# First attention of a two-layer Perceiver block: sum raw context rows, then apply the value matrix

## The chip, the cores and the metric

The kernel runs on one core of a Trainium2 chip. Its time is the device time of one execution in microseconds. A core has five engines with instruction queues of their own: TensorE (PE in the profile; PEld is its loading of weights), VectorE (DVE), ScalarE (ACT), GpSimd (POOL) and SyncE (SP, which here only issues transfers). They meet through semaphores. TensorE writes to eight PSUM banks of 128 partitions by 512 float32 values.

## The reference

Thirty-two batches of 64 latent rows of 256 values pass two layers. Everything is float32. The part that the change rewrites is the first cross-attention:

```
q = (layernorm(x) @ W_q)      8 heads of 64        (x: 32 x 64 x 256)
k = ctx @ W_k;  v = ctx @ W_v  8 heads of 64       (ctx: 32 x 256 x 192)
attn = softmax(mask(q k^T / 8));  out = attn v;  x = x + out @ W_o + b_o
```

After it come a self-attention over the 64 rows of a batch with 16 heads and a latent of 64, a ternary quantised feed-forward that is scaled by the largest absolute value over all rows, a second cross-attention (16 heads of 16) over the same context, a gated attention unit, and a routed layer of 160 experts of which each row takes 8.

## The kernel before

A **tile** is two batches, 128 rows; there are 16. The program has three stages, with a barrier after the first: phase 1 (both attentions of the first layer and the normalised rows), phase 2 (quantised layer, second cross-attention, gated unit, router), and the experts. The barrier is needed, as the quantised layer wants the largest value over all tiles.

The order of the instructions on each engine is fixed when the program is built. Every piece of work is a generator that emits some instructions and then yields a due time; `weave` (line 149) always takes up the piece that is due first, and each tile starts one `period` later than the one before. The due times only set the order: nothing waits for them on the chip. So each engine executes one list in order, and an instruction that waits for a semaphore holds up all behind it. `Turns.wait` and `Turns.done` count a named event of a tile on a semaphore of the engine that ends it.

Phase 1 per tile. The context comes by one transfer transposed (`cT`, 192 features down, 512 context rows across). `keys` makes four blocks of keys for two heads each, a product with the first 128 features (L1164) and one with the last 64 (L1169), in banks 0 to 3; ACT moves them out (L1178). `values` makes four blocks of values in the same way (L1188, L1193), again in banks 0 to 3, and ACT and DVE move two each (L1202). `queries` normalises the rows (stats on DVE, the power on POOL at L1140, L1220), transposes them (L1234) and multiplies by W_q (L1246) in bank 4. `attend` makes the scores (L1302), `unit` masks and reduces them on DVE (L1261), exponentiates on ACT with the row sums (L1269), and transposes the result on PE (L1282) through banks 4 and 5. `gather` multiplies the transposed weights with the values (L1320, 32 products of 64 x 64), divides by the sums (L1327), transposes (L1333), multiplies by W_o (L1344), and adds the residual (L1349). `latent`, `half` and `project` are the self-attention of a tile, from the stats of the sum through L1362 (normalised rows), L1367 (their transpose), L1381 to L1398 (projections), L1431 (scores), L1455, L1480 to the output product L1500 in banks 6 and 7.

Phase 2 per tile. `stage_c` clips (L322), transposes (L327), multiplies by the ternary matrix (L336), normalises (L351), transposes (L359) and makes the queries (L370), all in bank 6, and ACT writes them out in four pieces (L379, `qx`). `scores`, `softmax` and `mix` are the second attention (L394, L403, L409, L421, L454, L462) and its output product L482 in banks 0 to 5. `stage_e` is the gated unit: L492 adds the residual, L505 ends the normalisation, then L515, L525, L529, L551, L565, L587, L600 in banks 6 and 7. `stage_f` is the router. `keys_values` (L180 to L206) prepares the next tile's keys and values.

## Time and profile before

| | us |
|---|---|
| median of three runs | 1498.84 |
| all runs | 1498.4, 1498.84, 4469.35 |
| profiled execution | 1497.19 |
| its span in the trace | 1495.9 |

PE is busy for 88% of the span, DVE for 67%, ACT for 43%, POOL for 42%. On PE's record phase 1 lasts from 10 us to 503 us and phase 2 to about 1045 us; the experts take the rest. A busy PE row merges neighbouring products of one line; since the ends of products are modelled and overlap, the time that a group costs the queue is the distance from its start to the start of the next row. In the rows a float32 product appears as two records, a transpose as one.

### The profile page before, as it was taken

How to read it: one execution, taken by the hardware profiler on the slowest of the kernel's cores; microseconds unless marked ns; L12 is line 12 of the kernel's file. 1: busy time of each engine (PE TensorE's matmuls, PEld its weight loads, DVE VectorE, ACT ScalarE, POOL GpSimd, SP SyncE). 2: the span in 40 equal slices, each digit the busy share in tenths (PEclk: the TensorE clock that was granted, in tenths of full speed). 3: DMA queues.
4: the chain of work that ended last, by engine and by line, in shares of the span. 5: the costliest groups of instructions: out<-in, count | busy, mean ns of one | idle time of the engine just before them, and what ended most of it. 6: DMA issues, size and time to landing. Idle time of an engine off the chain costs nothing. (4 is left out here: it accounts for less than half of the span.)

```text
span 1495.9 us, 32549 instructions
## 1 busy us (share of the span) xinstructions
PE 1317.9 (88%) x10661; PEld 983.8 (66%) x10661; DVE 1004.3 (67%) x2889; ACT 641.1 (43%) x1926; POOL 624.1 (42%) x797
## 2 busy tenths in 40 slices
PE   4999999999998698888888888886899898899936
PEld 2666666666665466656666666665788888798825
DVE  2576666766766367777777777775587777766536
ACT  2435544544544265656665655662222222143200
POOL 0010010011010015566555555554577777777730
PEclk8999999999999699999999999998999999999969
DMA  9434342442400001111121111104699999988857
GB/s 308 139 114 143 102 151 93 140 156 90 149 30 1 28 19 49 49 56 64 57 66 49 49 52 64 60 35 137 212 351 309 312 303 300 311 290 280 265 223 321
DMA packets 153244, 221.57 MB, mean 148 GB/s; under 512 B 23757, under 2 KB 111084, under 8 KB 151032
## 3 DMA queue, kind: packets, MB, share of 16 engines
q1 hardware_dynamic: 51672, 97.24, 20.0%
q10 hardware_dynamic: 81536, 87.55, 17.6%
q0 software_dynamic: 19872, 34.71, 6.4%
q8 instruction: 89, 1.46, 0.4%
q14 instruction: 75, 0.61, 0.1%
HBM read 161.16 MB, written 99.61 MB: 174 GB/s over the span
## 5 line engine op out<-in xcount | busy, mean ns | idle before, releaser
L900 POOL DMA_INDIRECT y_d<-y,xg x286 | 279.5, 977 | 97.3 <-issue 59.8
L893 PE MATMUL bank<-pTC,ex 128*128 128x256 f32 x572 | 178.5, 394 | 25.9 <-DVE y L897 24.3
L887 ACT ACTIVATE ex<-bank 128x128 f32<-128x128 f32 x286 | 79.4, 278 | 275.0 <-PE bank L883 257.7
L883 PEld LDWEIGHTS bank<-ex,pTC 128*128 128x128 f32 x1144 | 175.0, 194 | 17.4 <-DMA pTC<-in_wexp 1.8
L883 PE MATMUL bank<-ex,pTC 128*128 128x128 f32 x1144 | 177.1, 278 | 0.4 <-DVE ex L875 0.2
L897 DVE COPY y<-bank 128x256 f32<-128x256 f32 x286 | 121.0, 423 | 83.2 <-DMA y_d<-y,xg 69.4
L710 POOL DMA_INDIRECT xs_d<-xw,slot_id x128 | 131.4, 1027 | 42.1 <-issue 36.8
L875 DVE COPY ex<-bank 128x256 f32<-128x256 f32 x286 | 119.5, 418 | 23.3 <-PE bank L871 22.1
L409 ACT ACTIVATE ex<-bank,nmC 128x256 f32<-128x256 f32 x256 | 120.4, 494 | 17.2 <-DVE nmC L403 15.4
L871 PE MATMUL bank<-ident,xg 128*128 128x128 f32 x572 | 110.8, 276 | 6.4 <-DMA xg<-xs_d 6.4
L893 PEld LDWEIGHTS bank<-pTC,ex 128*128 128x128 f32 x572 | 87.3, 193 | 38.6 <-ACT ex L887 21.1
L1471 POOL COPY recxB<-recB 128x128 f32<-128x128 f32 x32 | 8.4, 291 | 239.5 <-DVE recB L1466 239.5
L403 DVE TENSOR_REDUCE nmC<-bank 128x2 f32<-128x512 f32 x128 | 86.0, 685 | 17.2 <-PE bank L394 16.7
L421 PE MATMUL bank<-ident,ex 128*128 128x128 f32 x512 | 74.9, 280 | 17.6 <-ACT ex L409 13.5
L421 PEld LDWEIGHTS bank<-ident,ex 128*128 128x128 f32 x512 | 57.6, 142 | 38.0 <-ACT ex L409 22.2
L871 PEld LDWEIGHTS bank<-ident,xg 128*128 128x128 f32 x572 | 73.4, 144 | 6.8 <-DMA xg<-xs_d 6.8
L1164 PE MATMUL bank<-cT,wk0a 128*128 128x512 f32 x128 | 60.7, 619 | 10.3 <-DMA cT<-in_ctx 10.3
L316 POOL TENSOR_TENSOR stE<-stE,small 128x1 f32<-128x1 f32 x32 | 20.9, 652 | 111.4 <-DVE stE L313 111.4
L1269 ACT ACTIVATE sm<-sm,nm 128x256 f32<-128x256 f32 x128 | 63.8, 507 | 4.6 <-DVE nm L1261 4.4
L1188 PE MATMUL bank<-wv0a,cT 128*128 128x512 f32 x128 | 61.8, 605 | 0.0
L1140 POOL TENSOR_TENSOR stA<-stA,small 128x1 f32<-128x1 f32 x16 | 8.8, 549 | 121.7 <-DVE stA L1137 121.7
L1140 POOL TENSOR_TENSOR stB<-stB,small 128x1 f32<-128x1 f32 x32 | 20.3, 633 | 90.0 <-DVE stB L1137 90.0
(303 smaller groups left out, 2952.0 us busy)
## 6 DMA issues: line engine op xcount, KB each, us to landing
pTC<-in_wexp SPq DMA_DIRECT2D x286, 256.0 KB
xs_d<-zeros ACTq DMA_DIRECT2D x16, 2448.0 KB, 10.4
xg<-xs_d ACTq DMA_DIRECT2D x143, 272.0 KB, 4.9
cT<-in_ctx SPq DMA_DIRECT2D x32, 512.0 KB, 3.8
xg<-y_d SPq DMA_DIRECT2D x6, 1024.0 KB, 12.3
y_d<-y,xg POOLq DMA_INDIRECT x286
ex<-y_d SPq DMA_DIRECT2D x3, 1024.0 KB, 15.5
pTC<-y_d SPq DMA_DIRECT2D x3, 1024.0 KB, 10.2
```

The source lines that it names most:

```text
L403: D.done(i, "dve", dve.tensor_reduce(nm[:, u, :], bank[hp][:, :].rearrange("p (b n) -> p b n", b=2), AX.X, ALU.max, negate=True), f"m{u}")
L409: last = act.activation(ex[:, u, 256 * b:256 * b + 256], bank[hp][:, 256 * b:256 * b + 256], ACT.Exp, bias=nm[:, u, b:b + 1], accum_out=su ...
L421: last = pe.transpose(bk[:, q * P:(q + 1) * P], ex[:, u, q * P:(q + 1) * P], ident[:, :])
L710: pool.indirect_dma_start(out=xs_d, out_offset=bass.IndirectOffsetOnAxis(ap=slot_id[z][:, k:k + 1], axis=0), in_=xw[z][:, k, :], in_offset ...
L871: last = pe.transpose(bk[:, c * P:(c + 1) * P], xg[:, d % DOUBLES, b % 2, c * P:(c + 1) * P], ident[:, :])
L875: T.done("dve", dve.tensor_copy(xgT[z][:, :, :], bk[:, 0:2 * P].rearrange("p (c n) -> p c n", c=2)))
L883: last = pe.matmul(bk[:, 0:P], w[z][:, c * P:(c + 1) * P], xgT[z][:, c, :], start=(c == 0), stop=(c == 1))
L887: U.done("act", act.activation(h[z][:, :], bk[:, 0:P], ACT.Silu))
L893: D.done("pe", pe.matmul(bk[:, 0:DIM], h[z][:, :], w[z][:, DIM:2 * DIM], start=True, stop=True))
L897: D.done("dve", dve.tensor_copy(y[:, z, :], bk[:, 0:DIM]))
L900: pool.indirect_dma_start(out=y_d, out_offset=bass.IndirectOffsetOnAxis(ap=who, axis=0), in_=y[:, z, :], in_offset=None, bounds_check=last ...
L1269: last = act.activation(sm[:, j, n, :], sm[:, j, n, :], ACT.Exp, bias=nm[:, h:h + 1], scale=-1.0, accum_out=sums[:, h:h + 1])
```

## The change

Attention weights times values are `attn (ctx W_v)`, which equals `(attn ctx) W_v`. The new kernel computes the second form. It no longer makes values in phase 1. It loads the context a second time in its natural layout (`cN`, 512 context rows down, 192 features across, 384 KB a tile), multiplies the transposed weights with it (`blend`), and applies W_v head by head to the result. Since the sums now must be divided out earlier, each pair of heads is scaled on POOL before its transpose. The output needs no transpose any more. Keys use banks 0 and 1 alone, in two turns. In phase 2, `stage_c` works in bank 4 instead of 6, and `qx` has two buffers. All due times and both periods are new numbers.

The diff, cut to what is spoken of (a line of three dots marks what is left out):

```
@@ phase2, stage_c
...
             C.wait(pe, "xq", i)
-            E.wait(pe, "x5", i - 2)
+            C.wait(pe, "qx", i - 1)
+            D.wait(pe, "norm", i - 2)
             for c in range(2):
-                last = pe.transpose(bank[6][:, c * P:(c + 1) * P], xq[:, c * P:(c + 1) * P], ident[:, :])
+                last = pe.transpose(bank[4][:, c * P:(c + 1) * P], xq[:, c * P:(c + 1) * P], ident[:, :])
...
             C.wait(act, "q", i)
-            D.wait(act, "s1", i - 1)
+            D.wait(act, "s1", i - 2)
...
-                    last = act.activation(qx[:, m, :, h, :], src, ACT.Identity, bias=qb[:, m, h:h + 1], scale=qs[:, h:h + 1])
+                    last = act.activation(qx[z][:, m, :, h, :], src, ACT.Identity, bias=qb[:, m, h:h + 1], scale=qs[:, h:h + 1])
@@ phase2, softmax
...
             elif u == 0:
                 D.wait(pe, "norm", i - 1)
+                C.wait(pe, "qx", min(i + 1, TILES - 1))
@@ phase2, stage_e
...
             E.wait(pe, "xn", j)
-            C.wait(pe, "qx", j + 1 if j + 1 < TILES else j)
@@ phase2
-        period = 42.90
+        period = 67.32
...
-            parts += [(i * period, stage_c(i)), (i * period + 24.00, mix(i)), (i * period + 46.00, stage_e(i)), (i * period + 64.00, stage_f(i))]
+            parts += [(i * period - 15.00, stage_c(i)), (i * period + 24.00, mix(i)), (i * period + 46.00, stage_e(i)), (i * period + 64.00, stage_f(i))]
@@ phase1
+        for p in range(2):
+            pool.memset(high[p][:, :, :, :], 0.0).then_inc(s_setup, 1)
...
         def keys(i):
             z = i % 2
-            yield -287.91
-            K.wait(sp, "v3", i - 2)
+            yield 9.08
+            K.wait(sp, "k3", i - 2)
             sp.dma_start(cT[z][:, :, :], a["ctx2"][i]).then_inc(s_ctx[z], 16)
+            A.wait(sp, ("low0", "low1"), i - 2)
+            sp.dma_start(cN[z][:, :, :], a["ctxn"][i]).then_inc(s_nat[z], 16)
...
                 for m in (2 * p, 2 * p + 1):
-                    if m == 2 * p:
-                        K.wait(pe, f"v{m}e", i - 1)
-                        K.wait(pe, f"v{m + 1}e", i - 1)
-                    pe.matmul(bank[m][:, :], wka[:, m * P:(m + 1) * P], cT[z][:, 0, :], start=True, stop=False)
-            for p in range(2):
-                yield (15.24, -17.35)[p]
+                    if p == 0:
+                        A.wait(pe, f"t{m}", i - 1)
+                    else:
+                        K.wait(pe, f"k{m - 2}e", i)
+                    pe.matmul(bank[m % 2][:, :], wka[:, m * P:(m + 1) * P], cT[z][:, 0, :], start=True, stop=False)
+                yield (-162.62, -147.58)[p]
...
-        def values(i):
-        def values_out(i):
...
         def unit(i, j):
...
-            A.wait(pe, f"e{j}", i)
+            A.wait(dve, f"e{j}", i)
+            A.wait(dve, f"nrm{j}", i - 1)
+            A.done(i, "dve", dve.reciprocal(rec[:, 2 * j:2 * j + 2], sums[:, 2 * j:2 * j + 2]), f"rec{j}")
+            yield (90.45, 93.94, -18.59, -243.71)[j]
+            A.wait(pool, f"rec{j}", i)
+            A.done(i, "pool", pool.tensor_tensor(sm[:, j, :, :], sm[:, j, :, :], bc(rec[:, 2 * j:2 * j + 2].rearrange("p (n o) -> p n o", o=1), 2, 256),
+                                                 ALU.mult), f"nrm{j}")
+            yield (-350.32, -101.12, 108.13, 109.70)[j]
+            A.wait(pe, f"nrm{j}", i)
...
+        def blend(i, p):
+            z = i % 2
+            yield (107.67, 111.14)[p]
+            for j in (2 * p, 2 * p + 1):
+                A.wait(pe, f"pT{j}e", i)
+            if p == 0:
+                A.wait(pe, ("t2", "t3"), i)
+            else:
+                A.wait(pe, "low0e", i)
+                A.wait(pe, "high0e", i)
+            pe.wait_ge(s_nat[z], (i // 2 + 1) * 16)
+            rows = pT[:, 2 * p:2 * p + 2, :, :, :].rearrange("p j n c q -> p (j n) c q")
+            for b in range(2):
+                for c in range(2):
+                    pe.matmul(bank[2][:, 256 * b:256 * b + 256].rearrange("p (h q) -> p h q", h=4), cN[z][:, 2 * b + c, 0:P],
+                              rows[:, :, c, 64 * b:64 * b + 64], start=(c == 0), stop=(c == 1))
+            for c in range(2):
+                for b in range(2):
+                    last = pe.matmul(bank[3][64 * b:64 * b + 64, 256 * p:256 * p + 256].rearrange("p (h q) -> p h q", h=4), cN[z][:, 2 * b + c, P:CDIM],
+                                     rows[:, :, c, 64 * b:64 * b + 64], start=(c == 0), stop=(c == 1))
+            A.done(i, "pe", last, f"low{p}")
...
+            A.done(i, "act", act.copy(low[p][:, :, :], bank[2][:, :].rearrange("p (b n) -> p b n", b=2)), f"low{p}e")
...
+            for b in range(2):
+                r = slice(64 * b, 64 * b + 64)
+                last = dve.tensor_copy(high[p][r, :, b, :], bank[3][r, 256 * p:256 * p + 256].rearrange("p (h q) -> p h q", h=4))
+            A.done(i, "dve", last, f"high{p}e")
...
+            for n in range(2):
+                for c in range(2):
+                    for g in range(2):
+                        k, m = 2 * g + n, 2 * p + n
+                        cols = slice(D0 * (2 * m + g), D0 * (2 * m + g) + D0)
+                        dst = bank[5][64 * g:64 * g + 64, m * P:(m + 1) * P].rearrange("p (b q) -> p b q", b=2)
+                        last = pe.matmul(dst, (wva, wvb)[c][:, cols], low[p][:, :, 64 * k:64 * k + 64] if c == 0 else high[p][:, k, :, :],
+                                         start=(c == 0), stop=(c == 1))
+            A.done(i, "pe", last, f"head{p}")
...
         def rotate():
-            yield -19.74
+            yield 259.65
             fetched(dve, "o")
...
-        period = 33.66
+        period = 57.22
```

What the new numbers do to the order shows in three places. The names are those of buffers, with the line numbers of each kernel. The first is PE in phase 1, around the output product of the first attention (L1344 before, L1359 now) of tile i. Before, until the projections of its self-attention:

```order
L1344 MATMUL bank<-wo,oTA 128x256 x4
L1246 MATMUL bank<-xTA,wq 128x128 x8
L1169 MATMUL bank<-cT,wk0b 128x512 x4
L1367 MATMUL bank<-ident,xnB 128x128 x2
L1302 MATMUL bank<-kTA,qTA 64x256 x8
L1381 MATMUL bank<-xTB,wla 128x128 x2
```

Now:

```order
L1228 MATMUL bank<-xTA,wq 128x128 x8
L1359 MATMUL bank<-wo,oTA 128x256 x4
L1296 MATMUL bank<-kTA,qTA 64x256 x16
L1382 MATMUL bank<-ident,xnB 128x128 x2
L1396 MATMUL bank<-xTB,wla 128x128 x2
```

The query product moved ahead of the output product, half of the scores moved ahead of the transpose of `xnB`, and nothing is left between that transpose and the projection that reads it. The second place is PE in phase 2, from the output product of the second attention (L482 before, L484 now). Before:

```order
L370 MATMUL bank<-xTC,wqd 128x128 x4
L482 MATMUL bank<-wod,oTC 128x256 x2
L198 MATMUL bank<-wva,cT 128x256 x2
L201 MATMUL bank<-wvb,cT 128x256 x2
...
L515 MATMUL bank<-ident,xnE 128x128 x2
L525 MATMUL bank<-xTE,wqk 128x128 x2
L529 MATMUL bank<-wh,xTE 128x512 x2
L394 MATMUL bank<-kTC,qxC 128x256 x8
L551 MATMUL bank<-xTE,wh 128x128 x8
L565 MATMUL bank<-qk 128x128
L587 MATMUL bank<-att,hid 128x128 x4
```

The rows of L198 and L201 stand there twice. Now:

```order
L484 MATMUL bank<-wod,oTC 128x256 x2
L328 MATMUL bank<-ident,xq 128x128 x2
L395 MATMUL bank<-kTC,qxC 128x256 x8
L337 MATMUL bank<-tern,xqT 128x256 x2
L516 MATMUL bank<-ident,xnE 128x128 x2
L526 MATMUL bank<-xTE,wqk 128x128 x2
L530 MATMUL bank<-wh,xTE 128x512 x2
L360 MATMUL bank<-ident,xnC 128x128 x2
L552 MATMUL bank<-xTE,wh 128x128 x8
L371 MATMUL bank<-xTC,wqd 128x128 x4
L566 MATMUL bank<-qk 128x128
L423 MATMUL bank<-ident,ex 128x128 x4
```

The values of the next tile moved ahead of the output product, and the next tile's `stage_c` is spread between the products of the gated unit. L588, the weighted sum of that unit, comes after L423 and two further groups. The third place is ACT in the same stretch of phase 2, now:

```order
L365 COPY xTC<-bank 128x256
L410 ACTIVATE ex,sumsC<-bank,nmC 128x256 x4
L558 ACTIVATE th<-hid 128x512
L380 ACTIVATE qxC<-bank,qb,qs 128x2x64 x4
L572 ACTIVATE gu<-bank,bg 128x128
```

The queries (L380) are written out behind four exponentials and the tanh L558; before, their counterpart L379 stood behind the copy L364 alone.

## Rows read from the trace of the kernel before

**Rows 1.** Busy time of each engine in a stretch of phase 1 and one of phase 2.
```profile
core 0: us, PE busy (x) PEld busy (x) DVE busy (x) ACT busy (x) POOL busy (x), PEclk, DMA share, GB/s
200.00:250.00 50.00, 49.92 (x520) 33.08 (x520) 33.77 (x106) 25.98 (x69) 4.79 (x10) 1.00 0.38 123
...
700.00:750.00 50.00, 43.60 (x342) 31.15 (x340) 36.66 (x88) 30.70 (x100) 29.36 (x37) 1.00 0.17 59
```

**Rows 2.** PE in order of time, phase 1: start, duration, engine, line, operation, records.
```profile
253.13 1.95 PE L1246 MATMUL bank<-xTA,wq 128*128 128x128 f32 x16
...
256.93 0.44 PE L1367 MATMUL bank<-ident,xnB 128*128 128x128 f32 x2
...
269.99 1.99 PE L1193 MATMUL bank<-wv0b,cT 64*128 64x512 f32 x8
271.90 0.65 PE L1480 MATMUL bank<-pTB,vx 128*32 128x64 f32 x32
...
272.88 2.09 PE L1320 MATMUL bank<-vvA,pTA 128*64 128x64 f32 x64
274.90 1.13 PE L1500 MATMUL bank<-wos,oTB 128*128 128x256 f32 x4
275.87 0.60 PE L1333 MATMUL bank<-ident,oA 128*128 128x128 f32 x4
276.30 3.60 PE L1164 MATMUL bank<-cT,wk0a 128*128 128x512 f32 x8
279.74 0.38 PE L1234 MATMUL bank<-ident,xnA 128*128 128x128 f32 x2
```

**Rows 3.** DVE in order of time, phase 1: residual sum and what follows it.
```profile
248.55 0.81 DVE L1220 TENSOR_SCALAR xnA<-X,stA 128x256 f32<-128x256 f32 x1 [0.66 <-POOL stA L1140]
...
253.34 0.42 DVE L1349 TENSOR_TENSOR x<-bank,xbA 128x256 f32<-128x256 f32 x1 [0.74 <-PE bank L1344]
...
255.29 0.41 DVE L1362 TENSOR_SCALAR xnB<-x,stB 128x256 f32<-128x256 f32 x1 [0.66 <-POOL stB L1140]
```

**Rows 4.** Groups by shape on POOL: count, busy us, mean ns.
```profile
L1226 POOL TENSOR_TENSOR xbA<-X,bo 128x256 f32<-128x256 f32 x16 | 11.6, 722 | 0.0
...
L671 POOL TENSOR_TENSOR before<-before,sel 128x160 f32<-128x160 f32 x16 | 8.4, 523 | 55.9 <-DVE sel L667 55.9
```

**Rows 5.** Groups by shape on DVE and ACT, phase 1.
```profile
L1261 DVE CUSTOM_DVE_ANT_0 sm<-bank,mb 128x256 f32<-128x256 f32 x96 | 36.9, 423 | 2.2
...
L1269 ACT ACTIVATE sm<-sm,nm 128x256 f32<-128x256 f32 x96 | 47.9, 508 | 2.7 <-DVE nm L1261 2.5
```

**Rows 6.** PE in order of time, phase 2.
```profile
702.18 0.44 PE L515 MATMUL bank<-ident,xnE 128*128 128x128 f32 x2 [0.47 <-DVE xnE L505]
...
708.40 0.39 PE L565 MATMUL bank<-qk 128*128 128x128 f32 x2
709.66 1.16 PE L587 MATMUL bank<-att,hid 128*128 128x128 f32 x8 [0.88 <-DVE att L582]
...
729.51 1.13 PE L482 MATMUL bank<-wod,oTC 128*128 128x256 f32 x4 [0.19 <-DVE oTC L476]
730.48 1.03 PE L198 MATMUL bank<-wva,cT 128*128 128x256 f32 x4
...
734.65 0.44 PE L515 MATMUL bank<-ident,xnE 128*128 128x128 f32 x2 [0.82 <-DVE xnE L505]
735.55 0.71 PE L525 MATMUL bank<-xTE,wqk 128*128 128x128 f32 x4 [0.46 <-ACT xTE L520]
```

**Rows 7.** ACT in order of time, phase 2: the queries written out.
```profile
729.36 1.50 ACT L379 ACTIVATE qxC<-bank,qb,qs 128x128 f32<-128x128 f32 x4 [1.25 <-PE bank L370]
```

**Rows 8.** PE at the start, at the end of phase 1, and early in phase 2.
```profile
31.43 2.07 PE L1302 MATMUL bank<-kTA,qTA 64*64 64x256 f32 x32 [0.39 <-ACT kTA L1178]
...
502.98 0.27 PE L284 MATMUL bank<-ident,sc 128*1 128x128 f32 x1 [2.32 <-PEq L1594]
...
537.30 1.13 PE L482 MATMUL bank<-wod,oTC 128*128 128x256 f32 x4
```

More of the change, by code:

```diff
@@ L393, in scores @@
                     rows = slice(32 * hp, 32 * hp + 32)
[L394 removed]
+                    last = pe.matmul(bank[hp][:, 256 * b:256 * b + 256], qx[z][rows, m, b, :, :].rearrange("p h t -> p (h t)"),
                                      kT[z][rows, m, 256 * b:256 * b + 256], start=True, stop=True)
@@ L1103, in phase1 @@
         s_ctx = [sem(f"s_ctx1{z}") for z in range(2)]
+        s_nat = [sem(f"s_ctxn{z}") for z in range(2)]
         s_rot, s_prep = sem("s_rotated"), sem("s_prep")
@@ L1331, in gather @@
-            A.wait(pe, "pT3e", i)
-            for m in range(4):
-                last = pe.transpose(bank[5][:, m * P:(m + 1) * P], oA[:, m * P:(m + 1) * P], ident[:, :])
-            A.done(i, "pe", last, "oT")
-            yield 45.82
-            A.wait(act, "oT", i)
+            yield 122.20
+            A.wait(act, ("head0", "head1"), i)
             A.wait(act, "yp", i - 1)
             A.done(i, "act", act.copy(oT[:, :, :], bank[5][:, :].rearrange("p (m n) -> p m n", m=4)), "oTe")
-            yield -21.24
+            yield -102.80
```

355 lines of the change are left out of this document (164 added, 191 removed).

## The prediction

> **What bounds the kernel now.** I read the busy times of the stretches first, then PE in order of time through one tile of each phase, then what ended each of PE's idle times. In phase 1 PE is busy 49.92 of 50 us, DVE 33.77, ACT 25.98, POOL 4.79; in phase 2 PE is busy 43.60, DVE 36.66, ACT 30.70, POOL 29.36 [rows 1]. So phase 1 is the list of PE, and a product less is time gained only if no wait takes its place. Phase 2 is the same list with a few short waits, and what moves there is the waits. The granted clock is 1.00 in both stretches, that is 2.4 GHz. The experts after 1045 us are not touched, and I carry them over as they are.
>
> **Phase 1, work on PE.** Four groups go. The values are four products of 128x512 with 128 rows, the shape of the keys of L1164, which take 276.30 to 279.74 = 3.44 us; four with 64 rows, two side by side, 269.99 to 271.90 = 1.91; the 32 products L1320 take 272.88 to 274.90 = 2.02; the four transposes L1333 take 0.43 [rows 2]. Together 7.80 us a tile. Three come. L1314 is 8 products of 256 columns at full height and width, as many columns as L1164: 3.44. L1318 is 8 of 256 columns with 64 wide outputs in alternating halves, 2048 columns. L1320 also did 2048 such columns (32 of 64) in 2.02 us, less than the 3.44 of as many full-width columns, so its halves ran side by side [rows 2]: 2.0. The head products L1344 are 16 of 128 columns, again 2048, again in halves: 2.0. Together 7.45 us. The halving of the keys splits one group of 64-row products in two.
>
> The group of L1193 shows what a change of array shape costs: 1.91 us for columns that two abreast should take half of 3.44, so 0.19 more [rows 2]. The new list has some two more such changes in a tile, 0.2 to 0.4 us. Net work on PE: -0.35 + 0.3, about nothing. The Trainium skill (TensorEngine Tiling (Array Packing), section Key Properties) says that changing the tiling mode drains the array; by it too the splits eat the gain, and if all 18 changes of the new list cost the 0.19 of the row, the ones that are new still cost only 0.4.
>
> **Phase 1, waits.** The output product's successor started at 253.13; the residual sum L1349, the stats, the power on POOL and the normalised rows L1362 end at 255.29 + 0.41 = 255.70 [rows 2, 3]. That chain is 2.6 us, 2.7 with the hand-over to PE. Before, PE had the queries and half of the keys to do meanwhile, 253.13 to 256.93 = 3.80 us [rows 2]. Now only the scores stand between, 32 records of 2.07 us [rows 8]: PE waits 0.6 to 0.7 us in each tile. Behind the transpose of these rows nothing is left until the projection that reads them. The same pair back to back in phase 2 (L515, L525) costs 0.46 us [rows 6]. So each tile gains two waits, together 1.1 us.
>
> The new chain scores, softmax, multiply on POOL, transpose is longer than before. The trace has no 128x512 multiply on POOL. Its sums of 160 columns take 0.52 us and of 256 columns 0.72 [rows 4], so 0.0021 us a column and 1.25 us for 512 by the line; the bounds are 0.72 and, if two inputs cost in proportion to the width, 1.44. DVE can begin the mask and maximum after L1362, at 2.6 us from the start of the scores. Two units are 4 x 0.43 [rows 5], to 4.3; the exponentials of both (4 x 0.51 [rows 5]) end at 5.5; the sums' reciprocals stand behind the queries' copy on DVE, so the two multiplies run from about 6.4 to 9.0. PE reaches the transposes only at 9.8, behind the scores, the waits above, the projections and one half of the keys. Cost nothing, with 0.8 us to spare. The other two units have 4 us more. The copies of the blended rows on ACT (512 columns) are followed by the transposes of two units and of the self-attention, 2.1 us of cover for 1.9 us of two ACT copies; nothing, but with 0.2 us to spare. Those copies take the place of the values' copies, and DVE loses more than it gains. SP now waits for the blended rows before the next natural context; it has a tile and a half of time. The transfers are 384 KB a tile more and the clearing writes come two a tile instead of one; the DMA share was 0.38 [rows 1], so about 0.65: nothing.
>
> Sum of a phase 1 tile: 0.0 + 0.65 + 0.45 = +1.1, less what the rounding of the work may give: I take **+1.0 us**, times 14 tiles from the second to the fifteenth, +14. At the start the first normalisation no longer stands behind the wait for the last weights, which lets the first scores come some 3 us before 31.43 [rows 8], and the longer chain of the first tile, without other work beside it, takes 2 of them back: -1. At the end of the phase, the self-attention's last product moves ahead of 1.6 us of values of phase 2 and the first attention's tail keeps its length: -2.
>
> **Phase 2.** A tile has three kinds of waits on PE. (a) After L482 the gated unit's normalised rows: from 729.51 to 734.65 = 5.1 us [rows 6]. Before, L482 itself and the values covered all but 0.47 to 0.82; now L484, one transpose pair, eight scores and the ternary product cover 3.3 us. The wait becomes 1.8. The one behind it, 0.46 (L525), stays. (b) The waits of `stage_c`, 0.4 to 0.5 twice, and of L482, 0.19 [rows 6], go, since products of the gated unit stand between. So does the 0.88 before L587 [rows 6], which now has two microseconds of transposes and scores before it. (c) One comes. Bank 4 now holds the queries until ACT has written them out, and the first transpose L423 of the running softmax uses bank 4 and waits for it. PE reaches it one product (0.38) after the queries' product; the copy takes 1.50 us [rows 7], and stands on ACT behind four exponentials and the tanh, which end at about the time of that product. The wait is 0.1 + 1.5 + 0.15 - 0.3 = 1.4 us. If ACT is late, more. Sum: +1.2 (a, mean), -0.9 - 0.2 - 0.9 (b), +1.4 (c), and the middle of the softmax loses a wait of 0.5 and gains one of 0.6 where the seventh exponential stands behind the router's copy: +0.6, within ±0.8. By the walk through the whole tile, the waits are 4.0 us where they were 4.1. I take **0**, times 15. The first tile of phase 2 now has a second tile's `stage_c` ahead of its softmax. L482 came 537.30 - 502.98 = 34.3 us after the first product of the phase, with values behind it [rows 8]; now it has them, and the second chain with its waits, before it: +4.
>
> **Sum.** -1 + 14 - 2 + 4 + 0 = +15 us. The profiled execution took 1497.2 us around a span of 1495.9, and the median of three runs is 1498.8, 0.1% above. 1497.2 + 15 = **1512 us**, 0.9% over the median. About 2% is what a measurement of this kernel can tell from no change; the marks are 1469 and 1529.
>
> **Rivals.** *Waits in phase 2 gone.* The kernel gives `stage_c` a bank of its own and its queries two buffers, and if ACT writes them out in time and the gated unit's chain is shorter beside fewer neighbours, only some 2 us of wait remain in a tile. That is -1.9 x 15 = -28, and 1484 in all; with phase 1 also rid of its two waits, 1468. For it: 4.1 us of wait are there to be had. Against it: the 1.50 us copy and its place in ACT's list.
>
> *The shared port.* L1220 takes 0.81 us and L1362, the same operation and shape, 0.41 [rows 3]. The first ran beside a 0.72 us sum on POOL [rows 4], the second beside none. POOL now works 5 us more in every tile of phase 1. If each of the four multiplies holds up a DVE operation by that 0.4, 1.6 us a tile fall on a chain that has 0.2 us to spare at the second blend. It decides from that 0.2 on: +1.4 x 15 = +21, 1533, slower. Against it: the operations that stand beside the multiplies read PSUM, which L1220 does not. The Trainium skill (SBUF — State Buffer, section SBUF: two separate sides) says that the port pair of VectorE and GpSimd is an exclusive lock held for a whole instruction, for VectorE operations with two SBUF inputs or in a two-port mode; by it the loss would be a whole multiply where it strikes, but it would strike only the tiny reciprocals.
>
> *Halves not side by side.* If the 256-column products of L1318 and the heads run one after the other, they cost 3.44 each instead of 2.0, +2.9 x 16 = +46, 1558. L1320 speaks against it.
>
> *Nothing to see.* The waits that I add in phase 1 come out as 0.3 a tile and phase 2 gains 0.5: 1497, within 2%.
>
> **How the numbers follow.** Forecast as worked out, 0.50; nothing to see, 0.15; phase 2 waits gone, 0.15, of which a third passes the mark; port, 0.14; halves, 0.06. Faster by over 2%: 0.05 of the rival and as much again for a walk that erred on both phases, 0.11. Slower by over 2%: 0.14 + 0.06 less what stays below 1529, plus the upper end of the forecast, 0.22. Within: 0.67. An error of 0.7 us a tile in either phase is 10 us, so the forecast's own range is 1495 to 1530; to hold the time 8 times in 10 the range takes in the port and most of the fast rival: 1482 to 1540.
>
> **What would show it.** In phase 1: PE idle before L1382 for DVE and before L1396 for ACT, 0.6 and 0.46 us; L1318 and L1344 at 2.0 us a group; POOL's multiply at 1.25 us; no wait before L1272 and L1314. In phase 2: L423 waiting 1.4 us for ACT L380, L516 waiting 1.8 us for DVE, no wait before L588, and a tile of 32 us as before. It is wrong if PE shows idle time before the blends, if the multiply is over 1.6 us, or if L423 does not wait.

## The result, and the profile after

The changed kernel takes 1526.5 us (median of 8 runs, 1523.0 to 1527.5) against 1498.6 us of the kernel before on the same chip (median of 8 runs, one of which took 4469 us and is left out of the ratio): 1.0181 times as long, with an interval of 1.0170 to 1.0193. The forecast was 1512, so the sign was right and the size was half of what came: +13 against +28. The profiled execution took 1525.2 us around a span of 1523.8.

The busy times of the two stretches of [rows 1], after the change (engine busy time and instructions, PE clock, DMA share, GB/s):

```profile
200.00:250.00 50.00, 47.93 (x453) 34.70 (x451) 31.59 (x102) 21.11 (x54) 11.13 (x17) 1.00 0.71 228
700.00:750.00 50.00, 44.83 (x349) 31.29 (x347) 39.64 (x98) 32.58 (x104) 29.47 (x40) 1.00 0.18 61
```

PE loses 2 us of 50 in phase 1, where it had no wait, and gains 1.2 us of 50 in phase 2. One tile of phase 1 on PE, which answers to [rows 2]:

```profile
242.93 1.89 PE L1359 MATMUL bank<-wo,oTA 128*128 128x256 f32 x8
244.75 1.96 PE L1296 MATMUL bank<-kTA,qTA 64*64 64x256 f32 x32
247.28 0.44 PE L1382 MATMUL bank<-ident,xnB 128*128 128x128 f32 x2 [0.57 <-DVE xnB L1377]
248.18 0.71 PE L1396 MATMUL bank<-xTB,wla 128*128 128x128 f32 x4 [0.46 <-ACT xTB L1387]
...
258.93 1.99 PE L1314 MATMUL bank<-pTA,cNA 128*128 128x256 f32 x8
260.86 1.08 PE L1318 MATMUL bank<-pTA,cNA 128*64 128x256 f32 x8
261.87 1.09 PE L1272 MATMUL bank<-ident,sm 128*128 128x128 f32 x8
...
267.45 0.38 PE L1216 MATMUL bank<-ident,xnA 128*128 128x128 f32 x2
267.77 0.44 PE L1344 MATMUL bank<-mixlow,wv0a 128*64 128x128 f32 x4
...
269.66 1.13 PE L1515 MATMUL bank<-wos,oTB 128*128 128x256 f32 x4
270.63 1.95 PE L1228 MATMUL bank<-xTA,wq 128*128 128x128 f32 x16
272.42 0.81 PE L1359 MATMUL bank<-wo,oTA 128*128 128x256 f32 x3
```

The period is 272.42 - 242.93 = 29.49 us, where before it was 28.56. The two forecast waits are there, 0.57 and 0.46. The heads take 269.66 - 267.77 = 1.89 us, L1314 and L1318 take 1.93 and 1.01 for half a tile: halves do run side by side. The multiply on POOL, which I had put at 1.25 us between 0.72 and 1.44, takes 1.04:

```profile
L1259 POOL TENSOR_TENSOR sm<-sm,rec 128x512 f32<-128x512 f32 x64 | 65.8, 1039 | 165.0 <-DVE rec L1256 163.3
```

The steady tile of phase 1 is as forecast. Much of the rest is in the start. What ended PE's idle time from 20 to 100 us (total, times, longest; the first rows of the view of waits):

```profile
PE bank L1171 <- DMA cT<-in_ctx: 8.0, 2, 4.4
PE bank L1572 <- DVE both L1567: 3.8, 1, 3.8
PE bank L1228 <- ACT xTA L1221: 1.2, 1, 1.2
```

And the places themselves, on PE in order of time:

```profile
31.91 3.46 PE L1171 MATMUL bank<-cT,wk0a 128*128 128x512 f32 x4 [3.62 <-DMA cT<-in_ctx]
...
64.45 3.78 PE L1171 MATMUL bank<-cT,wk0a 128*128 128x512 f32 x4 [4.39 <-DMA cT<-in_ctx]
...
88.15 1.89 PE L1359 MATMUL bank<-wo,oTA 128*128 128x256 f32 x8
93.85 0.56 PE L1572 MATMUL bank<-sc,c_ones 128*128 128x1 f32 x2 [3.81 <-DVE both L1567]
94.27 2.05 PE L1574 MATMUL bank<-wod,both 128*128 128x256 f32 x4
96.25 3.67 PE L1296 MATMUL bank<-kTA,qTA 64*64 64x256 f32 x32
```

Here a wait of about four microseconds costs more than itself: L1171 then takes 3.78 us instead of 1.88, the scores L1296 3.67 instead of 1.96. Those are the two levels of PE's clock, 1.2 and 2.4 GHz, and each came after PE had idled. From one output product to the next the second tile takes 36.2 us and the third 36.8, where before it was 29.7 and 28.6.

The difference can be laid out by the starts of three products (before / after): the first output product 50.34 / 51.98, +1.6; from there to that of the last tile 426.7 / 453.2, +26.5, of which the second tile has 6.5, the third 8.3, and the other thirteen 0.91 each; from there to L284, the first product of phase 2, 25.95 / 31.5, +5.5; from L284 to the end of the span 992.9 / 987.2, -5.8. In this last stretch the first output product of phase 2 comes 7.0 us later (41.3 us after L284 instead of 34.3), and each of 15 tiles is 0.85 us shorter.

### The profile page after: what moved, and what is told of

Same layout as the page of the kernel before. It is cut to its first block and busy times, and to the rows that moved or that the text cites. A ratio compares the mean times of both kernels' runs of the same rounds, so it can differ in the third digit from the quotient of the medians.

```text
span 1523.8 us, 32134 instructions
## 1 busy us (share of the span) xinstructions
PE 1330.1 (87%) x10341; PEld 995.9 (65%) x10341; DVE 1003.0 (66%) x2953; ACT 636.0 (42%) x1926; POOL 685.6 (45%) x863
## 3 DMA queue, kind: packets, MB, share of 16 engines
q10 hardware_dynamic: 81536, 87.55, 17.2%
## 5 line engine op out<-in xcount | busy, mean ns | idle before, releaser
L894 PE MATMUL bank<-pTC,ex 128*128 128x256 f32 x572 | 178.3, 394 | 26.3 <-DVE y L898 23.0
L884 PEld LDWEIGHTS bank<-ex,pTC 128*128 128x128 f32 x1144 | 175.4, 194 | 17.2 <-DMA pTC<-in_wexp 1.5
L711 POOL DMA_INDIRECT xs_d<-xw,slot_id x128 | 127.2, 994 | 41.6 <-issue 36.7
L1259 POOL TENSOR_TENSOR sm<-sm,rec 128x512 f32<-128x512 f32 x64 | 65.8, 1039 | 165.0 <-DVE rec L1256 163.3
L894 PEld LDWEIGHTS bank<-pTC,ex 128*128 128x128 f32 x572 | 87.0, 192 | 40.1 <-ACT ex L888 26.3
L423 PE MATMUL bank<-ident,ex 128*128 128x128 f32 x512 | 74.4, 278 | 22.2 <-ACT pTC L429 21.7
L1171 PE MATMUL bank<-cT,wk0a 128*128 128x512 f32 x128 | 68.4, 661 | 20.5 <-DMA cT<-in_ctx 18.5
L423 PEld LDWEIGHTS bank<-ident,ex 128*128 128x128 f32 x512 | 57.4, 142 | 35.4 <-ACT pTC L429 27.3
L1314 PE MATMUL bank<-pTA,cNA 128*128 128x256 f32 x256 | 65.1, 398 | 1.0 <-ACT pTA L1278 0.7
L410 ACT ACTIVATION_READ_ACCUMULATOR ex<-bank,nmC 128x1 f32 x256 | 56.4, 220 | 0.0
```

Source lines behind the costliest of these rows:

```text
L410: last = act.activation(ex[:, u, 256 * b:256 * b + 256], bank[hp][:, 256 * b:256 * b + 256], ACT.Exp, bias=nm[:, u, b:b + 1], accum_out=su ...
L423: last = pe.transpose(bk[:, q * P:(q + 1) * P], ex[:, u, q * P:(q + 1) * P], ident[:, :])
L711: pool.indirect_dma_start(out=xs_d, out_offset=bass.IndirectOffsetOnAxis(ap=slot_id[z][:, k:k + 1], axis=0), in_=xw[z][:, k, :], in_offset ...
L884: last = pe.matmul(bk[:, 0:P], w[z][:, c * P:(c + 1) * P], xgT[z][:, c, :], start=(c == 0), stop=(c == 1))
L894: D.done("pe", pe.matmul(bk[:, 0:DIM], h[z][:, :], w[z][:, DIM:2 * DIM], start=True, stop=True))
L1171: pe.matmul(bank[m % 2][:, :], wka[:, m * P:(m + 1) * P], cT[z][:, 0, :], start=True, stop=False)
```

## The experiments

All ratios are to the kernel before, in the same session. Its median was 1498.6 us beside the changed kernel, 1497.2 beside e1 to e4, 1498.2 beside e5 to e8, 1497.7 beside e9 to e12 and 1498.0 beside e13 to e15. A difference to the changed kernel is therefore given in two ways: between the medians as they stand, and in brackets after the kernel before of each session is taken off. Four runs leave some 2.5 us of doubt on either.

**e1: the clearing writes one a tile again.** In the order, clearing got due times of its own; the period had grown from 33.66 to 57.22 (a tile is as long as ever; the numbers only sort), and they had stayed.

```
-                yield 28.0 * i
+                yield 47.6 * i
-        ... (40.00, clearing()) ...
+        ... (68.00, clearing()) ...
```

> The changed kernel with the 16 clearing writes (2448 KB each) spread over phase 1 as before: their due times are scaled with the period of the order (28 becomes 47.6, the first 68 instead of 40), about one a tile instead of two. Theory (the writes collide with the context loads and the 31 weight loads): PE's waits for the second and third context tile, 3.62 us at 28 us and 4.39 us at 60 us, fall below 1 us together, and the products behind the second one run at 2.4 GHz instead of 1.2 (3.78 us becomes 1.9): 8 to 10 us less, 1517. Rival 1 (the 384 KB more a tile of the context in its second layout are what is in the way): the waits stay at 8 us in all, 1525 to 1527. Rival 2 (the weight loads on the same queue as the third context tile delay it by their mere number): the first wait goes, the second stays, 1522.

Measured: 1518.1 us, 1.0145 (1.0128 to 1.0162), 8.4 us less (7.0). The wait for the second context tile, at 28 us, is gone; that for the third is now 2.29 us:

```profile
28.36 1.96 PE L1171 MATMUL bank<-cT,wk0a 128*128 128x512 f32 x4 [0.24 <-DVE nm L1243]
...
57.30 1.99 PE L1171 MATMUL bank<-cT,wk0a 128*128 128x512 f32 x4 [2.29 <-DMA cT<-in_ctx]
```

The theory holds for the second tile and for the clock: the product behind the wait runs at 2.4 GHz. It does not hold for the third tile, whose wait was to fall with the other below 1 us together. Rival 2, SP's own list, fits what is left, though no run takes it apart. In the changed kernel:

```profile
21.89 0.66 SPq L1159 DMA_DIRECT2D wf<-in_wf  x1
...
54.39 0.60 SPq L1150 DMA_DIRECT2D cT<-in_ctx  x1
```

SP issues the 31 weight loads from 21.89 us on and only then the third context tile. They take it 32.5 us; in the kernel before it was 17.8 (19.08 to 36.84), and in e1 it is still 30.4. The scaled due times do not bring the kernel before back, either: the first clearing write is issued at 22.4 us in e1, at 15.6 in the changed kernel and at 40.6 in the kernel before.

**e2: prepare's DVE part earlier.** `prepare` (weights of phase 2 put in shape) is a piece with a start of its own too. In the changed order PE's product L1572 still stands between L1359 and the scores, but DVE comes to L1561 to L1567 only behind the normalised rows of the same tile. Before, it came to them one chain earlier.

```
-            yield -197.30        # L1561 to L1567
+            yield -217.30
-            yield -904.44        # L1572
+            yield -197.30
```

> The changed kernel with the first part of prepare on DVE (sum of the ternary weights and the scaled biases, L1561 to L1567) one half tile earlier, ahead of the first copy of mixhigh; PE's list stays as it is. Theory (PE's 3.81 us wait before L1572 is only the order on DVE, which reaches this part behind the normalised rows xnB): the wait goes, and with it the half clock of the 3.67 us scores (1.96 otherwise), 2.05 us L1574 (1.1) and 0.56 us L1572 (0.28) behind it: 6 to 7 us less, 1520. Rival (DVE is then only waiting there for the last weights to land, so the wait moves to DVE and to the blend behind it): 0 to 2 us less, 1525.

Measured: 1519.9 us, 1.0148 (1.0131 to 1.0165), 6.6 us less (5.2); the wait before L1572 is gone from the trace, and the third tile takes 30.0 us instead of 36.8. The theory holds.

**e5: both.**

> The changed kernel with both: the clearing writes one a tile as before, and prepare's first part on DVE half a tile earlier. Theory (two separate one-off losses, 8.4 and 6.6 us, that add): 1511, 1.009 of the kernel before. What is then left of the +28 is the +0.93 us of every tile, the tail of phase 1 and the start of phase 2, less the gain in the tiles of phase 2. Rival (they are one loss, since either wait only takes up slack that the other left): 1518.

Measured: 1510.6 us, 1.0078 (1.0061 to 1.0095), 15.9 us less (15.4). The losses add, which the traces show better than the medians: up to the second tile's output product e1 saves 9.4 us and e5 9.6, and the third tile is 6.8 us shorter in e2 and in e5. What is left is 12.4 us over the kernel before.

**e8, e9, e10: what makes the writes collide.** In e8 and e9 the kernel before gets `yield 16.5 * i` and a start of 15 for its clearing writes, and in e9 also this, for six tiles:

```
+            if i < 6:
+                ...
+                sp.dma_start(IDLE[z]..., a["ctxn"][i]...).then_inc(s_nat[z], 16)
```

> The kernel before with its clearing writes twice as dense: due every 16.5 instead of 28, the first at 15 instead of 40, which gives it the rate of the changed kernel and none of its other edits. Theory (the dense writes collide with the early loads, whatever phase 1 computes): PE waits for the second or third context tile, 3 to 7 us more, 1500 to 1504. Rival (it takes the natural layout's 384 KB a tile as well to fill the transfer engines): 0 to 1 us more, 1497 to 1498.

> The kernel before with the dense clearing writes of e8 and, for its first six tiles, also the 384 KB of the context's second layout, loaded into two buffers that phase 2 uses only later (nothing reads them). So it has the transfers of the changed kernel, and its own order on PE. Theory (the transfers hurt only because the changed order reads a context tile earlier: the third at 60.1 us, where the kernel before reads it at 75.3): 0 to 1 us more, 1497 to 1499. Rival (the transfers are too many for any order): PE waits 3 to 8 us for the second or third context tile, 1501 to 1506.

Measured: e8 1498.2 us, 0.9998 (0.9988 to 1.0007); e9 1498.3 us, 1.0008 (0.9998 to 1.0018). Neither waits for a context tile behind the first, though in e9 the DMA share is 1.08, 1.08, 1.05 and 1.01 in the four stretches of 10 us from 20 us on, as much as in the changed kernel (1.08, 1.08, 1.03, 1.09). But e9 does not have the transfers of the changed kernel where it matters, though its expectation says so: its first two clearing writes are issued at 29.3 and 38.0 us, where the changed kernel's are at 15.6 and 22.5. So its context tiles land sooner. The second one, issued at 14.44 us in e9 and at 14.69 in the changed kernel, with the time to its landing:

```profile
cT<-in_ctx SPq DMA_DIRECT2D x1, 512.0 KB, 12.7
cT<-in_ctx SPq DMA_DIRECT2D x1, 512.0 KB, 17.2
```

In e9 the second and third tiles land at 27.1 and 53.8 us, in the changed kernel at 31.9 and 64.4. The changed order wants them at 28.3 and 60.1, and would have found both in e9. So e9 does not show that the order matters. What speaks for it is a comparison of two traces: the kernel before reads these tiles at 45.4 and 75.3, behind the landings of the changed kernel.

In e10 the changed kernel keeps the dense writes and does without the second layout:

```
-            sp.dma_start(cN[z][:, :, :], a["ctxn"][i])...
+            sp.dma_start(cN[z][0:1, :, :], a["ctxn"][i][0:1])...
```

> The changed kernel with the context's second layout left out but for one of its 128 rows (the blends use zeros in its place, so this output is not the reference's); the clearing writes stay as dense as in the changed kernel. Theory (the dense writes are what delays the context tiles; the second layout is 1.1 of some 16 MB in the first 65 us, 3 us of transfer): the waits for context tiles behind the first fall from 8.0 us to 5 or 6, 2 to 3 us less, 1523 to 1525. Rival (the second layout, on the same queue and ahead of the tile that is waited for, is the cause): both waits go, as with the sparse writes, 1517 to 1519.

Measured: 1521.0 us, 1.0151 (1.0134 to 1.0168), 5.5 us less (4.7), between theory and rival. No wait for a later tile is left, and the second tile takes 29.5 us, not 36.2. Two things eat part of the gain. Its first loads stand behind a clearing of the buffers that I had added, and its first product starts at 12.7 us instead of 10.5. And ACT's issue of a clearing write held up the exponentials behind it:

```profile
35.07 6.48 ACTq L1540 DMA_DIRECT2D xs_d<-zeros  x1
...
41.60 0.51 ACT L1254 ACTIVATE sm<-sm,nm 128x256 f32<-128x256 f32 x1 [5.03 <-issue]
```

PE then waits 2.73 us for the multiply on POOL that needs them, and runs the next groups at half clock. So the rival is nearer: taking away either the dense writes or the second layout removes most of the waits for context. That an order which reads a tile 15 to 17 us earlier is needed as well follows from the read and landing times above and has no experiment of its own.

**e3 and e4: one phase of each.** e3 has phase 1 of the kernel before and phase 2 of the changed one, e4 the reverse; the functions are swapped whole.

> Phase 1 of the kernel before (values for all positions, one layout of the context, its order), phase 2 of the changed one (stage_c in bank 4, two query buffers, its order). Theory (the two phases add; the trace of the changed kernel has phase 2 and the rest 5.8 us shorter, made of 7 us more up to the first output product of phase 2 and 0.85 us less in each of 15 tiles): 1492 to 1494, that is 5 to 7 us below the kernel before. Rival (what I forecast: a tile of phase 2 unchanged and 4 us more at its start): 1502. A second rival: the faster tile of phase 2 comes from the calmer transfers or the later start, then 1498 to 1500.

> Phase 1 of the changed kernel, phase 2 of the kernel before (stage_c in bank 6, one query buffer, its order). Theory (the two phases add; in the changed kernel phase 2 began 33.7 us later than before): 1498.6 + 33 = 1531 to 1533. Rival (what I forecast for phase 1: +11): 1510. It also gives the cost of phase 1 by itself: product work, two waits a tile of 0.57 and 0.46 us, and the one-off pieces at its start and end.

Measured: e3 1490.8 us, 0.9957 (0.9940 to 0.9973), 6.4 us below the kernel before and the fastest of all; e4 1531.8 us, 1.0230 (1.0213 to 1.0247), +34.6. Both theories hold: the phases add, 34.6 - 6.4 = 28.2.

**e11: the transpose that waits for bank 4.** One number of phase 2's `softmax`:

```
-            yield (37.97, 32.98, ...)[u]
+            yield (32.90, 32.98, ...)[u]
```

> The changed kernel with one number changed in phase 2: the transpose of the softmax's unit 0, which uses bank 4, comes before that of unit 1 (bank 5) and before the 16 scores behind it, which is the order that I had assumed. Theory (bank 4 is held by the queries until ACT has written them out, at 746.94 us in the tile shown; now 1.1 us of scores and a transpose cover that): PE waits 1.4 to 1.6 us there, and the 1.02 us wait for pTC behind it shrinks by as much as it can, so +0.4 to +0.6 us in each of 15 tiles: 1532 to 1536. Rival (the copy is in time anyway): no change, 1526. If the wait behind it doesn't shrink: 1547 to 1550.

Measured: 1541.4 us, 1.0290 (1.0273 to 1.0308), 15 us more (15.8), between what I expected and the upper end. The waits of twelve tiles, 600 to 980 us:

```profile
PE bank L423 <- ACT qxC L380: 17.6, 12, 1.5
PE bank L423 <- ACT pTC L429: 5.7, 12, 0.5
```

The wait for bank 4 is 1.46 us, as big as forecast (1.4), when unit 0 is first. The wait behind it shrinks from 1.5 a tile to 0.5.

**e6, e12, e14: phase 1 without its waits.** As e5, with another order: between L1359 and L1382 now stand L1228 and L1515, the scores follow L1382, and L1495 and L1500 stand behind the heads. The residual sum of the self-attention counts on a semaphore set of its own, so that DVE can do it after xnB.

```
-            yield 122.20         # gather: oT
+            yield 115.50
-            yield -102.80        # L1359
+            yield 116.20
-            yield -272.89        # L1495, L1500
+            yield 147.60
-            yield -137.27        # L1515
+            yield 150.00
-            yield 109.12         # L1382
+            yield 103.00
-            yield -436.36        # L1396
+            yield 104.50
...
```

> As e5_zeros_prepare, and another order on PE in each tile of phase 1, so that work stands in both waits: the heads, then L1495 and L1500 (they cover the copy of oT), the output product L1359, the next tile's queries L1228, the self-attention's L1515 (now three groups, 4.8 us, stand between L1359 and the transpose L1382), L1382, the next tile's scores L1296 (they cover the copy of xT), L1396. On DVE the residual sum of the self-attention follows xnB instead of preceding it. Theory (the +0.93 us a tile are the waits of 0.57 before L1382 and 0.46 before L1396): 15 tiles less 1.03 us, 15 us below e5, 1496; phase 1's steady tile 28.5 us. Rival 1 (changes of array shape cost, and the waits only hid them): 28.9 to 29.5 us a tile, 1503 to 1511. Rival 2 (DVE reaches the masks 0.4 us later behind the scores and the chain of scores, softmax, POOL and transposes then makes PE wait before L1171 or L1314): no gain, 1511 or more.

Measured: 1499.8 us, 1.0010 (1.0000 to 1.0021), 10.8 below e5, not 15. The steady tile is 28.81 us. The new order wants the third context tile sooner, at 54.2 us and not 56.1: PE waits 3.61 us for it where e5 waited 1.01, half clock follows, and the second tile takes 35.3 us instead of 30.6. Both waits are gone, and a new one of 0.59 has come where L1495 and L1500 had stood:

```profile
250.68 1.08 PE L1318 MATMUL bank<-pTA,cNA 128*64 128x256 f32 x8
252.35 0.44 PE L1216 MATMUL bank<-ident,xnA 128*128 128x128 f32 x2 [0.59 <-DVE xnA L1202]
...
255.48 1.89 PE L1359 MATMUL bank<-wo,oTA 128*128 128x256 f32 x8
257.21 1.95 PE L1228 MATMUL bank<-xTA,wq 128*128 128x128 f32 x16
258.99 1.03 PE L1515 MATMUL bank<-wos,oTB 128*128 128x256 f32 x4
259.86 0.41 PE L1382 MATMUL bank<-ident,xnB 128*128 128x128 f32 x2
```

e12 moved L1216 behind the heads, and phase 2's first keys and values forward in the tail as in e7.

> As e6_waits_covered, with the next tile's first transpose L1216 behind the heads, where xnA is ready (in e6 PE waited 0.59 us for it, 14 times, 8.3 us in all), and with the first keys and values of phase 2 moved up as in e7. Theory: 8 us below e6 and nothing for the tail, 1491 to 1492, phase 1's steady tile 28.5 us. Rival 1 (the copy of xT is now the late one before L1228): 1496 to 1500. Rival 2 (the moved keys of phase 2 now gain, since the wait behind L1359 was 1.6 us and not 3.8): 1488.

Measured: 1508.6 us, 1.0060 (1.0042 to 1.0078), 9 worse than e6. The gap of 0.59 became one of 0.74 in the middle of the heads, which by the code need the copies of the second blend; the steady tile is 28.96 us. In the profiled executions 4.3 us more are lost from the last output product to L284 (33.5 us against 29.2), and 2.0 in the last tile of phase 2 (see below). e14 left L1216 in its place and moved xnA forward on DVE instead (queries' start from 55.18 to 52.4).

> As e13, and on DVE the next tile's normalised rows xnA ahead of the sums of the self-attention (L1463), so that the transpose L1216 does not wait (0.59 us a tile in e6). PE's list is that of e13. Theory (a tile of phase 1 without waits is its product work, 28.8 less 0.59 = 28.2 us, against 28.56 in the kernel before, which is the -0.35 and +0.2 to +0.4 that I had put down): 14 tiles less 0.59, 8 us below e13, 1489. Rival (the later sums make PE wait at L1500 or L1495 instead): no gain, 1497.

Measured: 1499.4 us, 1.0005 (0.9992 to 1.0018), 4.4 below e13. The steady tile is 28.57 us with one gap of 0.2, so 28.4 of work, against 28.56 before. The lesser product work is there, and it is worth 0.2 us a tile. It was to be 8 us below e13, not 4.4; in the profiled execution, the slowest of its ten, the wait for the third context tile is 4.21 us.

**e7, e13, e15: the tail of phase 1.** The tail is what PE does from the last output product L1359 to L284. e7 is e5 with phase 2's first keys behind the last output product (start of `keys_values(0)` from 1009.61 to 975.00).

> As e5_zeros_prepare, and at the end of phase 1 the first keys and values of phase 2 moved up: L180 and L184 (3.0 us at full clock) between the last output product L1359 and the transpose L1382, L198 and L201 (3.6 us) behind L1413. Theory (the tail is 5.5 us longer than before because PE idles 3.77 us there and then runs at 1.2 GHz from 511 to 527 us, where before it did so from 488 to 494): the wait falls to about 0.7 us, the clock stays at 2.4 GHz, 6 to 9 us below e5, 1502 to 1505. Rival (the waits only move behind the moved products, to kx, pB, pTB and oTB, and the clock falls there): 0 to 3 us below e5, 1508 to 1511.

Measured: 1510.4 us, 1.0067 (1.0046 to 1.0088), six runs from 1503.1 to 1512.3: no gain in the median. The wait fell from 3.77 to 1.00 us and the clock stayed at 2.4 GHz for a while, but waits came further on:

```profile
496.23 0.44 PE L1382 MATMUL bank<-ident,xnB 128*128 128x128 f32 x2 [1.00 <-DVE xnB L1377]
...
508.00 1.66 PE L1470 MATMUL bank<-ident,pB 128*128 128x128 f32 x8 [1.65 <-ACT pB L1460]
...
...
519.21 0.37 PE L284 MATMUL bank<-ident,sc 128*1 128x128 f32 x1 [4.12 <-PEq L1609]
```

Even so the stretch from the last output product to L284 is 3.0 us shorter than in e5, 28.6 against 31.65. What takes that away in the profiled execution lies where the edit changes nothing: 3.2 us more in the second tile (a wait of 2.60 us for the third context tile, 1.01 in e5) and 2.1 in the last tile of phase 2. So the trace does not show that the edit is worth nothing.

> As e6_waits_covered, with phase 2's first keys and values in the tail of phase 1 where the kernel before has them: of the keys only L180 between the last scores L1446 and the transposes L1470, L184 behind those, the first half of the values before L1495, the second before L1515. Theory (the tail is the chain of the last tile's self-attention to L284, and L184 and the values lengthen it or fill its waits by where they stand; the chain took 25.95 us from the last output product in the kernel before, 31.5 in the changed one, 29.2 in e6): 26 to 27 us, 2 to 3 us below e6, 1497. Rival (what is left of the tail is the half clock after the 1.6 us wait, wherever the keys stand): 29 us, 1499 to 1500.

Measured: 1503.7 us, 1.0033 (1.0016 to 1.0051), slower than e6. The order was not the one that the expectation names: the two halves of phase 2's values stood ahead of L1495 and ahead of L1515, each one place earlier than in the kernel before. From the last output product to L284 it took 29.5 us. The 2 us by which its profiled execution is slower than e6's behind L284 are again the last tile of phase 2, 31.3 us against 29.3. e15 mends that, on top of e14:

```
-            yield (19.4, 21.9)[t] if i == 0 else ...
+            yield (22.4, 24.9)[t] if i == 0 else ...
```

> As e14, and the two halves of phase 2's first values (1.7 us each) one place later in the tail, which is where the kernel before has them: the first between L1500 and L1515, the second behind L1515. In e13 and e14 they stood ahead of L1495 and ahead of L1515. Theory (the tail is the chain of the last self-attention, and what stands in it lengthens it): from the last output product to L284 27.5 to 28 us where e13 had 29.5 and e14 29.4, 1.5 to 2 us less, 1497.5. Rival (those waits are there anyway, 0.7 and 1.0 us, and the time shows up elsewhere, as the 4.1 us before L284 or as the half clock at the start of phase 2): 29 us or no gain in the whole, 1499.

Measured: 1493.6 us, 0.9976 (0.9967 to 0.9986), 5.7 us below e14, three times what I expected (4.3 by the ratios; the two were timed in different sessions).

```profile
501.87 1.03 PE L198 MATMUL bank<-wva,cT 128*128 128x256 f32 x4
...
506.15 0.27 PE L284 MATMUL bank<-ident,sc 128*1 128x128 f32 x1 [2.62 <-PEq L1609]
```

The chain from the last output product to L284 fell from 29.4 us (483.02 to 512.46) to 26.7. Half of that is not the edit's: up to the scores L1446 both kernels have the same order and the same waits, and e14 takes 1.5 us longer there, at half clock. From these scores to L284 e15 is 1.3 us shorter, near the 1.5 to 2 expected. The spans of the two profiled executions differ by 9.5 us, and most of it lies where the kernels are alike: 3.6 us before the last output product (the third context tile is waited for 2.37 us, not 4.21) and 2.7 in the last tile of phase 2. There both have the same order and wait 1.84 us, but only e14 (first two lines) runs at half clock behind it:

```profile
996.67 0.69 PE L516 MATMUL bank<-ident,xnE 128*128 128x128 f32 x2 [1.84 <-DVE xnE L507]
997.82 1.23 PE L526 MATMUL bank<-xTE,wqk 128*128 128x128 f32 x4 [0.46 <-ACT xTE L521]
989.56 0.44 PE L516 MATMUL bank<-ident,xnE 128*128 128x128 f32 x2 [1.84 <-DVE xnE L507]
990.46 0.71 PE L526 MATMUL bank<-xTE,wqk 128*128 128x128 f32 x4 [0.46 <-ACT xTE L521]
```

So the edit accounts for about 1.3 us, and the rest of the 5.7 is not shown to be its work.

## Why the prediction was right and wrong

**Product work of phase 1: right in sum, in part by errors that cancel.** Nothing net was forecast (-0.35 + 0.3); e14 shows -0.2. But the three new groups take 7.75 us a tile where I had put 7.45 (L1314 alone 3.82, not 3.44), and the keys in two turns take 5.85 where they took 5.36. Against that, what went had cost 8.0 and not 7.8, and the groups that stayed came out 0.3 us shorter. Halves ran side by side, so the rival that they would not is out.

**The waits of a phase 1 tile: right.** +1.0 forecast, +0.91 measured, at the two places named. e6 takes both away. That something else waits as soon as work is moved (0.59, then 0.74, then 0.2) shows how little slack the list has.

**The transfers: this step failed.** I wrote: "The transfers are 384 KB a tile more and the clearing writes come two a tile instead of one; the DMA share was 0.38 [rows 1], so about 0.65: nothing." The share of a steady stretch (0.71 measured) is right and was the wrong stretch to read. The first 65 us also carry the rows of X and the 31 weight loads of phase 2, and there the engines were full before the change too (1.15 and 1.11 from 10 to 30 us, 0.89 and 0.83 from 30 to 50). Then I had not asked when each context tile is now read. It cost 7 to 8 us (e1), and what is left there of the third tile's wait comes on top. The Trainium skill (DMA: Bandwidth & Descriptors, section Queues, rings and completion order) says that an engine takes turns between its queues' rings packet by packet; the trace does not show the turns, but fits them: ACT's writes and SP's loads stretched each other. A clearing write landed after 10.8 us (median to 130 us) before, and after 15.6 us, at most 27.8, in the changed kernel; a context tile (`cT`) after 7.5 us before, and after 9.1, at most 17.2, now.

**`prepare`: a step that was missing.** I had costed the fourteen tiles as alike and taken the second and third with them. A piece with its own start, put in other places on PE and DVE by the new numbers, cost 5 to 7 us (e2). Both losses are one kind: due times that weren't rescaled or that fell elsewhere.

**The start: forecast -1, came +1.6,** since the first scores did come 5.1 us earlier (26.3 instead of 31.4 in [rows 8]) and were then followed by the 3.62 us wait. Without that wait the first output product comes at 46.9 us in e1 and 48.0 in e5, 3.4 and 2.3 us earlier than before, so the gain itself was there.

**The end of phase 1: forecast -2, came +5.5.** The products of phase 2 between the last tile's steps lengthened its chain instead of leaving it, and the 3.77 us wait for xnB (before 2.46), because DVE had the previous tile's residual sum and normalised rows in front until 508.5 us, was followed by 16 us at 1.2 GHz (before: 6 us). e15, whose order differs in both, has 26.7 us. How the 5.5 us divide between order and clock stays open.

**Phase 2: wrong by 10 us in the other direction** (+4 forecast, -5.8 measured). Its start cost 7.0 us, not 4. A tile gained 0.85 us, where I had taken 0. The waits of twelve tiles (600 to 980 us) add up to 10.5 + 8.3 + 6.3 + 5.5 + 5.5 + 4.2 + 2.7 + 2.3 = 45.3 us before, of which these are the two largest:

```profile
PE bank L587 <- DVE att L582: 10.5, 12, 0.9
PE bank L421 <- ACT ex L409: 8.3, 24, 0.5
```

After, they add up to 33.4, so 2.8 us a tile instead of 3.8:

```profile
PE bank L423 <- ACT pTC L429: 18.4, 25, 1.0
PE bank L526 <- ACT xTE L521: 5.5, 12, 0.5
PE bank L516 <- DVE xnE L507: 5.0, 12, 0.4
PE bank L328 <- DVE xq L322: 4.5, 12, 0.5
```

The 1.4 us for bank 4 did not come, which by the prediction's own signs makes it wrong. The first transposes behind the queries are those of unit 1, in bank 5; unit 0's come after 16 scores:

```profile
745.23 0.39 PE L566 MATMUL bank<-qk 128*128 128x128 f32 x2
745.45 0.60 PE L423 MATMUL bank<-ident,ex 128*128 128x128 f32 x4
745.98 1.15 PE L395 MATMUL bank<-kTC,qxC 32*128 32x256 f32 x16
747.08 0.63 PE L423 MATMUL bank<-ident,ex 128*128 128x128 f32 x4
```

ACT's copy (745.43, 1.51 us) ends at 746.94, just in time. I had read the order by line, and both units have the same line; the size was right (1.46 in e11), the place wrong. The wait of L516 is 0.41 and not 1.8. Against that, one I did not forecast came: 1.02 us before L423 for pTC, which ACT copies only behind its eight pieces of the gated unit.

**The rivals.** "Waits in phase 2 gone" is right in part: a quarter of them went, 1.0 of 3.8 us a tile. "The shared port" did not show: L1202 beside a sum on POOL still takes 0.81 us and L1377 0.41, as in [rows 3], the masks beside the multiplies take 0.42, and a reciprocal beside one takes 0.17 us instead of 0.15. Its 1533 was nearer to the result than the forecast, but by a mechanism that didn't act.

**The sum.** Start +2.6 against the forecast, tiles of phase 1 +12.5, end of phase 1 +7.5, start of phase 2 +3, tiles of phase 2 -12.7: 25.6 us too low and 12.7 too high. That the sign came out right, and half of the size, owes much to these two meeting.

## What to carry to other kernels

When a change shortens or reorders a steady tile, write down for every load when it is issued and when it is first read, before and after, and do the sum for the busiest stretch of the transfers, not for the mean. Then take each piece of work that has a schedule of its own (clearing, weight preparation, the seam to the next phase) as a separate term: here the steady tile of phase 1 came out to 0.1 us and such pieces cost some 20 us. Where two edits are bundled, time them apart: phase 2 alone is 0.4% faster than the kernel before (e3), and phase 1, with its order redone, is still 2 to 3 us behind the one it replaces (e15 is 4.4 us below the kernel before, e3 6.4). And when two profiled executions differ, compare first the stretches in which the kernels are alike: here these differed by 2 to 4 us.

## What the runs showed of the hardware

In these traces every wait of 3.6 to 4.4 us between full stretches is followed by products at half clock. The scores behind the 3.81 us wait took 3.67 us instead of 1.96, and in the tail the half clock lasted from 511 to 527 us while PE had work but for short waits. Waits of 0.57 and 0.46 us in each tile of a full stretch left the clock at 1.00. Waits in between went either way: the same order with the same waits (1.84, 0.46 and 2.48 us) in the last tile of phase 2 took 31.3 us in e14 and 28.6 in e15, by how much of it ran at half clock, and 1.60 us before L1382 was followed by half clock in e14 and not in e15.

The issue of a transfer can itself be slow, on either queue, and holds up what stands behind it. SP's of the second context tile at 14.69 us took 6.46 us (5.56 in the kernel before), against 0.6 for the third. The third was issued only at 54.39 us, behind the weight loads (before: 42.6), and read at 64.45. In e10 one of ACT's took 6.48 us, and the exponentials behind it came 5.03 us later.
